# A second DMA queue for the recurrence's weights, and buffers of their own for six input pieces

## The edit

- ScalarE issues the four transfers of the recurrence's weights on its own queue, ahead of its first rounding of x.
- The input pieces 6 to 11 land in buffers of their own (later used by the second layer norm), and SyncE issues all 12 without a wait; cond, the rest of x and the first ada weights follow.
- Seven warm-up matmuls stand where four did.
- The late x is rounded in two halves after steps 0 and 1, and its low part is formed by VectorE after steps 1 and 2, not by GpSimd after step 0. The first ada unit goes ahead of the late input units.
- Conversions beside the recurrence may stand at three steps of four, less those where VectorE has layer-norm work, from step 4 on; before they stood at odd steps from step 5 on.

```diff
--- before.py
+++ after.py
@@ -26,11 +26,11 @@
 W_SLOTS = 16
 BANKS = 3
 SLOT = 16
-WARM = 4
+WARM = 7
 ROWS = 4
 SEEDED = 6 * QUARTER
 EARLY = T // 2
-FIRST_CONV = 5
+FIRST_CONV = 4
 KEPT = 14
 
 PACE = {"mean": 0, "mean_here": 1, "center": 1, "square": 2, "scale": 3, "var": 3, "var_here": 4, "rstd": 4, "spread": 5,
@@ -94,7 +94,7 @@
     free_steps = [s for s in range(1, T) if s not in by_layer_norm]
     late = [("part", ("G", 1, c), n) for c in range(3 * KC) for n in range(2)]
     ada = [("part", ("A", i), n) for i in range(6) for n in range(2)]
-    in_turn = late[:5] + ada[0:2] + late[5:9] + ada[2:4] + late[9:] + ada[4:]
+    in_turn = ada[0:2] + late[:8] + ada[2:4] + late[8:] + ada[4:]
     pause = (EARLY + 5, EARLY + 8)
     turn_steps = [s for s in free_steps if s not in pause][:len(in_turn)]
     for s, part in zip(turn_steps, in_turn):
@@ -182,11 +182,13 @@
                 last_use[piece_of[u] + i] = u
 
 
+    dve_norm = {SLOT * (slot + 1) + PACE[stage] for slot in range(T // SLOT - 1) for stage in ("center", "scale", "norm", "shift", "low")}
+    conv_steps = [s for s in range(FIRST_CONV, T) if s % ROWS != 2 and s not in dve_norm]
     todo = list(range(3 * KC, len(pieces)))
     ended = set()
     with_conv = {s: [] for s in range(T)}
     for s in range(T):
-        if s >= FIRST_CONV and s % 2 and todo and (todo[0] < W_SLOTS or last_use[todo[0] - W_SLOTS] in ended):
+        if s in conv_steps and todo and (todo[0] < W_SLOTS or last_use[todo[0] - W_SLOTS] in ended):
             with_conv[s].append(("conv", todo.pop(0)))
         with_conv[s] += sides[s]
         ended |= {st[1] for st in sides[s] if st[0] == "part" and st[2] == 1}
@@ -237,6 +239,8 @@
             loads.append(("piece", st[1]))
         elif st[0] == "part" and st[1][0] == "A" and st[2] == 0:
             loads += [("ada", st[1][1] * KC + k) for k in range(KC)]
+    aside = [("piece", c) for c in range(RAW_SLOTS, 3 * KC)]
+    loads = [ld for ld in loads if ld not in aside]
     load_place = {ld: n for n, ld in enumerate(loads)}
 
     ctx = ExitStack()
@@ -271,6 +275,7 @@
                 return [sb(f"ln2_{name}{i}", shape, where=below) for i in range(count)]
 
             ln_c, ln_sq = tiles("centered", [P, KC, P]), tiles("square", [P, KC, P], 2) * 2
+            raw_aside = ln_c + ln_sq[:2]
             ln_mean, ln_rstd_row, ln_diag = (tiles(n, [P, P]) for n in ("mean", "rstd_row", "diag"))
             ln_veps, ln_rstd = (tiles(n, [P, 1]) for n in ("veps", "rstd"))
         qT, kT = ([sb(f"{n}T{i}", [P, 4, TOK]) for i in (1, 0)][::-1] for n in "qk")
@@ -324,7 +329,7 @@
         s_h0 = sem("s_h0")
         s_x_hi, s_x_lo, s_gi_b, s_ps0 = sem("s_x_hi"), sem("s_x_lo"), sem("s_gi_b"), sem("s_ps0")
         s_whh = [sem(f"s_whh{k}") for k in range(KC)]
-        s_raw = [sem(f"s_raw{i}") for i in range(RAW_SLOTS)]
+        s_raw, s_aside = [sem(f"s_raw{i}") for i in range(RAW_SLOTS)], [sem(f"s_aside{i}") for i in range(len(aside))]
         s_w_hi, s_w_lo = sem("s_w_hi"), sem("s_w_lo")
 
         s_unit, s_act_took, s_dve_took = sem("s_unit"), sem("s_act_took"), sem("s_dve_took")
@@ -366,8 +371,11 @@
 
         def raw_of(ld):
 
+            if ld in aside:
+                n = aside.index(ld)
+                return raw_aside[n][:].rearrange("p c t -> p (c t)"), s_aside[n], 16
             n = load_place[ld]
-            return raw[n % RAW_SLOTS], s_raw[n % RAW_SLOTS], 16 * (n // RAW_SLOTS + 1)
+            return raw[n % RAW_SLOTS][:], s_raw[n % RAW_SLOTS], 16 * (n // RAW_SLOTS + 1)
 
         def piece(w):
             return w_hi[w % W_SLOTS], w_lo[w % W_SLOTS]
@@ -481,9 +489,9 @@
         @block.sync
         def _(sp):
             def load(ld):
-                n = load_place[ld]
                 to, s, _ = raw_of(ld)
 
+                n = load_place.get(ld, 0)
                 if n >= RAW_SLOTS:
                     kind, w = loads[n - RAW_SLOTS]
                     if kind == "piece":
@@ -501,24 +509,24 @@
                 else:
                     what, q, i = pieces[w]
                     src = DATA[what][4 * q + i]
-                sp.dma_start(to[:], src).then_inc(s, 16)
+                sp.dma_start(to, src).then_inc(s, 16)
 
             for n in range(2):
                 sp.dma_start(xT[:, 2 * n:2 * n + 2, 0:EARLY], x[:, 2 * n:2 * n + 2, 0:EARLY]).then_inc(s_x[n], 16)
-            for ld in loads[:3]:
+            for ld in loads[:2]:
                 load(ld)
             for n, src in (("b_ih", b_ih), ("b_hh", b_hh)):
                 sp.dma_start(cols[n][:], src).then_inc(s_cols, 16)
+            for ld in loads[2:RAW_SLOTS] + aside:
+                load(ld)
             sp.dma_start(condT[:], cond).then_inc(s_cond, 16)
-            for ld in loads[3:3 * KC]:
+            sp.dma_start(xT[:, :, EARLY:], x[:, :, EARLY:]).then_inc(s_x[2], 16)
+            for ld in loads[RAW_SLOTS:RAW_SLOTS + KC]:
                 load(ld)
-            for k in range(KC):
-                sp.dma_start(whh[:, k], whh_d[:, k]).then_inc(s_whh[k], 16)
-            sp.dma_start(xT[:, :, EARLY:], x[:, :, EARLY:]).then_inc(s_x[2], 16)
             for n, src in (("ada_b", ada_b), ("qk_b", qk_b), ("wo_b", wo_b), ("w1_b", w1_b), ("w2_b", w2_b)):
                 sp.dma_start(cols[n][:], src).then_inc(s_const, 16)
             behind_gru = pieces.index(("V", 0, 0)) + RAW_SLOTS
-            for ld in loads[3 * KC:]:
+            for ld in loads[RAW_SLOTS + KC:]:
                 load(ld)
                 if ld == ("piece", behind_gru):
 
@@ -562,14 +570,6 @@
                         pool.wait_ge(s_h[x2], s + 1)
                     by_half = lambda t: t.rearrange("p (x c) b -> p x c b", c=2)
                     nc.gpsimd.tensor_tensor(by_half(xr[:, :, :, s]), by_half(xT[:, :, s, :]), h_now(s + 1), ALU.add).then_inc(s_xr, 1)
-                    if s == 0:
-
-                        x_flat = xT[:].rearrange("p c t b -> p c (t b)")
-                        for n in range(2):
-                            two = slice(2 * n, 2 * n + 2)
-                            pool.wait_ge(s_x_hi, n + 3)
-                            nc.gpsimd.tensor_tensor(x_lo[:, two], x_flat[:, two, EARLY * SEQ:], x_hi[:, two].bitcast(F32), ALU.subtract)\
-                                .then_inc(s_x_lo, 1)
                 elif st[0] == "fold":
 
                     _, c, half = st
@@ -610,11 +610,17 @@
 
             act.wait_ge(s_fill, 5)
             nc.scalar.activation(warm[:], eps[:], ACT.Sigmoid)
+            for k in range(KC):
+                act.dma_start(whh[:, k], whh_d[:, k]).then_inc(s_whh[k], 16)
 
             x_flat = xT[:].rearrange("p c t b -> p c (t b)")
-            for n in range(2):
+
+            def early_x(n):
                 act.wait_ge(s_x[n], 16)
                 nc.scalar.copy(x_hi[:, 2 * n:2 * n + 2], x_flat[:, 2 * n:2 * n + 2, 0:EARLY * SEQ]).then_inc(s_x_hi, 1)
+
+            early_x(0)
+            early_x(1)
 
             def input_part(x2, s):
 
@@ -643,11 +649,11 @@
                         nc.scalar.activation(n_zh[x2][:, :, :, 0], an[x2][:, :, :, 1], ACT.Tanh).then_inc(s_n[x2], 1)
                         if s + 1 < T:
                             input_part(x2, s + 1)
-                    if s == 0:
-
-                        act.wait_ge(s_x[2], 16)
-                        for n in range(2):
-                            nc.scalar.copy(x_hi[:, 2 * n:2 * n + 2], x_flat[:, 2 * n:2 * n + 2, EARLY * SEQ:]).then_inc(s_x_hi, 1)
+                    if s < 2:
+                        if s == 0:
+                            act.wait_ge(s_unit, done(("G", 0, 3 * KC - 1)))
+                            act.wait_ge(s_x[2], 16)
+                        nc.scalar.copy(x_hi[:, 2 * s:2 * s + 2], x_flat[:, 2 * s:2 * s + 2, EARLY * SEQ:]).then_inc(s_x_hi, 1)
                     if s == T - 1:
 
                         nc.scalar.activation(warm[:], eps[:], ACT.Exp)
@@ -658,7 +664,7 @@
 
                     if w >= W_SLOTS:
                         act.wait_ge(s_unit, done(last_use[w - W_SLOTS]))
-                    nc.scalar.copy(piece(w)[0][:], src[:]).then_inc(s_w_hi, 1)
+                    nc.scalar.copy(piece(w)[0][:], src).then_inc(s_w_hi, 1)
                 elif what == "G":
                     _, late, c = st
                     act.wait_ge(s_unit, done(st))
@@ -825,13 +835,20 @@
                     a, b = half(0, s), half(1, s)
                     for step in (*a[:3], b[0], a[3], *b[1:]):
                         step()
+                    if 0 < s < 3:
+
+                        n = s - 1
+                        two = slice(2 * n, 2 * n + 2)
+                        dve.wait_ge(s_x_hi, n + 3)
+                        nc.vector.tensor_tensor(x_lo[:, two], x_flat[:, two, EARLY * SEQ:], x_hi[:, two].bitcast(F32), ALU.subtract)\
+                            .then_inc(s_x_lo, 1)
                     if s % ROWS == 2 and s + 2 < T:
                         seed(s // ROWS + 1)
                 elif what == "conv":
```

(4 more changed lines are left out.)

## The program it belongs to

```python
def cell(h, x):                      # 64 steps, h starts as cond
    gi = x @ W_ih + b_ih
    gh = h @ W_hh + b_hh
    i_r, i_z, i_n = jnp.split(gi, 3, axis=-1)
    h_r, h_z, h_n = jnp.split(gh, 3, axis=-1)
    r = jax.nn.sigmoid(i_r + h_r)
    z = jax.nn.sigmoid(i_z + h_z)
    n = jnp.tanh(i_n + r * h_n)
    h_new = (1.0 - z) * n + z * h
x = x + gru(cond, x)                 # x: (64, 64, 512)
shift1, scale1, gate1, shift2, scale2, gate2 = jnp.split(cond @ ada_w + ada_b, 6, -1)
x1 = _ln(x) * (1.0 + scale1) + shift1
a = attention(x1 @ qkv_w + qkv_b)    # 16 heads of 128
x2_in = x + gate1 * (a @ out_w + out_b)
x2 = _ln(x2_in) * (1.0 + scale2) + shift2
y = x2_in + gate2 * (gelu(x2 @ ffn_w1 + ffn_b1) @ ffn_w2 + ffn_b2)
out = x + y
```

## Where the time went without the edit

| | |
|---|---|
| median of 3 runs | 566.05 us (565.33 to 566.68) |
| profiled execution | 565.63 us, span 563.8 us |
| cores | 562.2 to 563.8 us |
| PE busy | 543.9 us (96%) |
| DVE busy | 320.1 us (57%) |
| ACT busy | 254.4 us (45%) |
| DMA | 42.09 MB, mean 75 GB/s |
| first matmul of the input units | 9.78 us |
| first matmul of the recurrence | 31.85 us |

### One profiled run, no edit

The page is one execution under the profiler, slowest core; times in us unless marked ns, Lnnn a source line. Parts: engine busy times, 40 slices in busy tenths (PEclk is TensorE's granted clock), DMA queues, the critical chain, the costliest instruction groups (busy, mean ns, idle before and its releaser), DMA issues.

```text
span 563.8 us, 17483 instructions; the slowest of 8 cores (562.2 to 563.8 us)
## 1 busy us (share of the span) xinstructions
PE 543.9 (96%) x7124; PEld 477.5 (85%) x7124; DVE 320.1 (57%) x1003; ACT 254.4 (45%) x837; POOL 61.0 (11%) x125
## 2 busy tenths in 40 slices
PE   5989999999988999999999999999999999999997
PEld 4978888888877888888998888888888999998886
DVE  5345666666676656665344667237426687674224
ACT  4535555555554444554451823423443247665110
POOL 1020000110001001100000000000000663000041
PEclk8899999999999999999999999999999999999999
DMA  6870332111234200000051335332331202260002
GB/s 179 222 241 2 115 80 75 40 42 40 70 103 133 78 3 2 3 3 3 1 151 63 111 110 151 84 85 76 94 95 38 76 3 76 76 184 3 1 0 75
DMA packets 23184, 42.09 MB, mean 75 GB/s; under 512 B 3520, under 2 KB 4800, under 8 KB 23104
## 3 DMA queue, kind: packets, MB, share of 16 engines
q1 hardware_dynamic: 23104, 40.97, 25.2%
HBM read 39.92 MB, written 1.05 MB: 73 GB/s over the span
## 4 chain that ended last, share of the span: by engine, by line
PE 62%; DVE 2%; ACT 1%; issue 1%; POOL 0%; DVEq 0%; ACTq 0%; POOLq 0%
PE ps_u L935 46%; PE ps_gates_odd L1033 6%; PE ps_gates_even L1033 4%; PE ps_gates_odd L1095 2%; PE ps_gates_even L1066 1%; PE ps_ln L1118 1%; PE ps_gates_even L1076 1%; PE ps_ln L1125 0%; DVE normed_lo L476 0%; DVE ln_centered L469 0%; PE ps_gates_odd L1118 0%; ACT w_hi L661 0%; PE ps_gates_odd L1125 0%; ACT ln_centered L740 0%; DVE ps_u L882 0%
## 5 line engine op out<-in xcount | busy, mean ns | idle before, releaser
L834 DVE TENSOR_TENSOR w_lo<-raw,w_hi 128x512 fp32r<-128x512 f32 x108 | 74.3, 697 | 61.7 <-ACT w_hi L661 60.5
L1033 PE MATMUL ps_gates_even<-whh,h 128*32 128x192 f32 x2048 | 90.8, 329 | 6.0 <-DVE h L813 4.7
L1033 PE MATMUL ps_gates_odd<-whh,h 128*32 128x192 f32 x2048 | 90.8, 329 | 1.5 <-DVE h L813 1.5
L1033 PEld LDWEIGHTS ps_gates_even<-whh,h 128*32 128x32 f32 x2048 | 77.4, 138 | 14.2 <-DVE h L813 6.0
L1033 PEld LDWEIGHTS ps_gates_odd<-whh,h 128*32 128x32 f32 x2048 | 77.3, 138 | 8.7 <-DVE h L813 3.1
L637 ACT ACTIVATE rz<-rz_turned 128x32 f32<-128x32 f32 x128 | 30.5, 238 | 106.0 <-DVE rz_turned L789 99.5
L661 ACT CAST w_hi<-raw 128x512 fp32r<-128x512 f32 x108 | 64.5, 616 | 1.6 <-PE ps_u L935 1.3
L935 PE MATMUL ps_u<-normed_hi,w_hi 128*128 128x256 f32 (+1 forms) x288 | 59.5, 328 | 0.7 <-DVE normed_lo L476 0.5
L935 PE MATMUL ps_u<-normed_hi,w_lo 128*128 128x256 f32 (+1 forms) x288 | 59.1, 322 | 0.0
L935 PE MATMUL ps_u<-normed_lo,w_hi 128*128 128x256 f32 (+1 forms) x288 | 56.5, 318 | 0.0
L935 PEld LDWEIGHTS ps_u<-normed_hi,w_lo 128*128 128x128 f32 x288 | 44.9, 189 | 6.4 <-issue 2.5
(11 more groups left out here) (135 smaller groups left out, 761.5 us busy)
## 6 DMA issues: line engine op xcount, KB each, us to landing
raw<-in_w SPq DMA_DIRECT2D x32, 256.0 KB, 2.7
raw<-in_ada SPq DMA_DIRECT2D x24, 256.0 KB, 3.4
raw<-in_wq SPq DMA_DIRECT2D x16, 256.0 KB, 2.8
raw<-in_wk SPq DMA_DIRECT2D x16, 256.0 KB, 3.0
raw<-in_wv SPq DMA_DIRECT2D x16, 256.0 KB, 2.8
raw<-in_wo SPq DMA_DIRECT2D x16, 256.0 KB, 3.0
raw<-in_wih SPq DMA_DIRECT2D x12, 256.0 KB, 4.8
whh<-in_whh SPq DMA_DIRECT2D x4, 768.0 KB, 11.5
```

The lines of the kernel that those rows point to most:

```text
L834: nc.vector.tensor_tensor(piece(w)[1][:], src[:], piece(w)[0][:].bitcast(F32), ALU.subtract).then_inc(s_w_lo, 1)
L1033: last = nc.tensor.matmul(ps_gates[s // ROWS % 2][j * QUARTER:(j + 1) * QUARTER, x2], h[s % ROWS][:, k // 2, :, k % 2, 1], whh[:, k, j, x2 ...
```

## Measured

Run time went up by 1.2%.

| | before | after |
|---|---|---|
| median | 565.71 us (4 runs) | 572.71 us (4 runs, 572.19 to 573.09) |
| ratio | | 1.0118, interval 1.0106 to 1.0131 |
| spans of the cores | 562.2 to 563.8 us | 568.7 to 571.3 us |
| step 0 begins, mean of the 8 cores | 30.24 us | 38.90 us |
| from there to the end of the core, mean | 532.68 us | 530.76 us |

The last two lines are the start of the first recurrence matmul in each core's timeline, and the core's span less that start. The loss is all ahead of step 0 (+8.66 us); behind it 1.9 us come back; together +6.7 us of the 7.0 us.

The account below looks back on a forecast made before the run. TensorE, 96% busy, was taken as the bounding chain, moved only by step 0's start or shorter steps. 566.05 less 2.0 (earlier step 0) less 1.0 (GpSimd subtractions) gave 563.0 us, range 559.0 to 568.0.

Parts of the forecast that it names:

- Step 0 of the recurrence: Start of the recurrence on TensorE: all 12 pieces issued at once, weights moved beside them, start near 29.8 us, 2 us earlier.
- the sum of the bytes before step 0: Transfers before step 0: 6.8 MB at 230 to 290 GB/s from about 2 us, ending at 25 to 31 us, taken as 27.
- 3 us for the last piece: Before step 0: about 3 us more for converting, multiplying and evicting the last piece after it lands.
- a later first unit: Before step 0: sharing the transfers delays the first unit by about as much as the extra warm-up matmuls may bring back.
- the gain of three more warm-up matmuls: TensorE before the first unit: they fill part of the 4.3 us idle and may regain part of the 3.1 us half-clock cost.
- The rival that was named: Before step 0: weights hold the transfers until about 15 us, step 0 near 36 us, 569.2 us; slower had chance 0.19.
- The steps behind step 0: After step 0: two GpSimd subtractions (2.56 us) overlapping a 1.27 us VectorE scan move to VectorE behind two steps, 1.0 us gained.

## Looking back

### Why the prediction was wrong

**What was forecast.** Step 0 of the recurrence (its first time step, which needs all 12 input units) 2 us earlier, since the 6.8 MB that it needs would land by 27 us, and 1 us less in the steps behind it: 563.0 us, with 559 to 568. Measured: 572.71 us, ratio 1.0118 (1.0106 to 1.0131).

**The main cause.** The recurrence's weights, 3.15 MB that TensorE doesn't need until all 12 input units are done, were issued on a second queue beside x and the input pieces, and took 3.15 of the 4.40 MB that moved from 5 to 20 us. The input pieces (256 KB of input weights for each unit) starved: on the slowest core the third of them, issued from 3.97 us on, was rounded at 21.0 us, TensorE stood for 5.4 us, and step 0 began at 38.90 us instead of 30.24 (means of the cores). With the weights alone put back behind the pieces, and the rest of the change kept, the ratio to the kernel before was 0.9981 (0.9968 to 0.9993) and step 0 began at 29.85 us. With that move alone made in the kernel before, it was 1.0193 (1.0173 to 1.0213): 580.06 us against 569.61 us.

**The step that failed.** The prediction took the sum of the bytes before step 0, divided it by the rate, and added 3 us for the last piece. The bytes did go as forecast: 6.15 MB by 24 us, at 280 to 318 GB/s from 5.4 us on where the kernel before had moved 192 to 249 GB/s up to 24 us (at the slower of its two rates, 230 GB/s, the sum ends at 31.6 us and not at 31, which changes nothing). But that sum holds only if TensorE has done the other 11 units by the time that the last piece lands. The 12 units take 17 us at full clock (1.42 us each) and need the pieces one by one. At 21.3 us TensorE was still in the second unit, so 10 units were left behind it, the first of them at half clock, and they set step 0, not the landing. Nor did the landing set it before: there TensorE was busy for 14.2 of the 14.3 us from 9.70 to 24.00, so fuller transfers alone had next to nothing to bring. With the weights put back, and 307 to 323 GB/s, step 0 began at 29.85 us against 30.24, 0.4 us and not 2 (two chips). The account for the slowest cores, 31.85 to 40.70 us, +8.85 us: the first unit 2.4 us later (9.78 to 12.15); the gap 5.4 us; half clock for 9.7 us of matmuls (12.15 to 15.9 and 21.3 to 27.3 us) instead of 6.3 us, half of the difference, 1.7 us; less about 0.6 us, since in the kernel before three units ran at 1.6 us each and not at 1.42. The prediction had let a later first unit and the gain of three more warm-up matmuls cancel; the one cost 2.4 us here, and the other brought nothing.

**Why the second queue took so much.** It was the length of its rows. The weights lie in rows of 6 KB per partition, the input pieces in rows of 2 KB, and the two queues moved equal numbers of packets, most of them one row each: 204 and 201 from 12 to 16 us in the changed kernel, with 1.10 and 0.04 MB, as SyncE's were then mostly the 48-byte rows of the bias columns. Where those columns had been moved out of SyncE's queue, a piece came every 3.1 us with both queues full, 84 of some 310 GB/s, close to one part in four. With the same weights cut into rows of 1.5 KB on the same queue, 957 and 957 packets passed from 14 to 24 us, with 1.43 MB of weights and 1.74 MB of the rest; SyncE's queue moved 2.00 MB from 5 to 20 us instead of 1.25, step 0 began at 33.53 us instead of 38.90, and the ratio was 1.0035 instead of 1.0118. (Issuing the short rows also took ScalarE until 7.3 to 8.4 us instead of 3.8 to 5.9, so not all of this is the sharing.) The small bias columns, 256 rows of 48 bytes in SyncE's queue, show the same: moved ahead of the pieces they put the first unit off from 11.63 to 16.64 us, and in a queue that was alone they had landed by 8.8 to 10.7 us instead of 17.9 to 20.3. The Trainium skill, "DMA: Bandwidth & Descriptors", section "Queues, rings and completion order", says that each DMA engine goes round the queues that have work, a packet of several descriptors at a time. By that rule turns are what is shared, not bytes. The traces agree, with the equal counts above and with 72% of the bytes from 5 to 20 us for the 6 KB rows and 53% for the 1.5 KB rows; they don't show how many rows make a turn.

**The rival that was named came true, and was priced too low.** The prediction had a way to the other side in which the weights take most of the transfers until about 15 us, TensorE starts at 13 us and step 0 at 36 us, 569.2 us, and gave slower a chance of 0.19. It began at 12.15 us on the slowest core; the weights took until about 19 us, step 0 began at 40.70 us, and the time was 572.71 us. It had left out that TensorE would run dry again after the second unit, and the small columns in the queue. No row of the kernel before showed two queues at once; but the row lengths could be read from the layouts, and weights that no one waits for gain nothing by landing first. That should have weighed more.

**The wait for the bias columns was not the cause.** TensorE's gap of 5.4 us ended at VectorE, which stood for the second of them (b_hh) from 12.86 to 20.29 us. With the columns loaded first this wait was gone and the ratio was 1.0134: the waiting only moved ahead of the first unit. And in the changed kernel the third piece had not come before 21 us either. With the columns on ScalarE's queue the kernel took 570.78 us beside 572.69 us for the changed kernel on that chip. So moving them out of that queue is worth about 1.9 us of a loss of 7.3 us; the weights were issued 0.9 us later in that run, and what that brought is not known apart.

**The steps behind step 0: right in kind, low in size.** Forecast 1.0 us, for GpSimd's two subtractions that stretched a VectorE scan to 1.27 us. That scan is 0.22 us now and the step 3.51 us instead of 4.41 us, 0.9 us. Over the whole rest 1.9 us came back; the other 1.0 us lies in later steps and behind the recurrence, and no run took it apart.

**The warm-up matmuls: no gain in the changed kernel.** Seven instead of four ended at 7.15 us; TensorE then idled for 5.0 us and ran at 0.55 of its clock, near 1.2 GHz, from 9.7 to 16 us, as the four had been followed by 4.4 us idle and 0.50. In the kernel with the weights back on SyncE, core 5 idled for 1.49 us only and its first four matmuls took 0.71 us instead of 1.19, at 2.4 GHz from the start. So they can be worth something where the first piece is early; no run took the three extra ones away.

### What to carry to other kernels

A sum of bytes over the rate tells when the last byte lands, not when the engine that consumes them is done: set each arrival against the work that stands behind it. Where the consumer was busy all the time before, faster transfers have nothing to bring. A second queue is not free room: it takes turns with the first, and long rows take more bytes per turn, so data that isn't needed yet belongs behind the data that is, in the same queue. Short rows in a queue are dear when another queue has long ones.

### What the runs showed of the hardware that was not expected

- Two full queues shared the DMA engines by the number of packets, not of bytes, most packets being one row: 204 to 201 packets with 1.10 to 0.04 MB (rows of 6 KB against mostly 48 bytes), 957 to 957 with 1.43 to 1.74 MB (1.5 KB against 2 KB).
- 12 KB in 256 rows of 48 bytes, moved ahead of the first piece, put the first unit off by 5.0 us while the other queue had 6 KB rows; 256 rows of 6 KB at 297 GB/s are 5.3 us.
- Two queues moved no more than one that never ran dry: 308 GB/s from 9.7 to 16 us with two, 323 GB/s with one (means of the 8 cores, on two chips).
